# A chunked attention: its output in its own pair of PSUM banks, copied at once, and its squares summed later on ScalarE

### Which function is being tuned?

```python
def step(carry, inp):                       # one token
    Hkk, Hkv = carry
    qt, kt, vt, gt = inp
    d = jnp.exp(gt)[..., None, None]
    Hkk = d * Hkk + kt[..., :, None] * kt[..., None, :]
    Hkv = d * Hkv + kt[..., :, None] * vt[..., None, :]
    xq = qt
    for _ in range(2):
        xq = qt - 0.25 * jnp.einsum('bhk,bhkl->bhl', xq, Hkk)
    return (Hkk, Hkv), jnp.einsum('bhk,bhkv->bhv', xq, Hkv)
...
o = o * alpha[..., None]
o = o * jax.lax.rsqrt(jnp.mean(o * o, axis=-1, keepdims=True) + 1e-06) * norm_w
return o.reshape(B, T, 16 * 64) @ Wo
```

### What was edited?

The output goes to banks 6 and 5 (`o_bank`) instead of 4 and 5. The first half of the next product, in bank 4, has no wait for ScalarE any more, and the second half waits for one copy. Of the output only the copies are made at once; ScalarE squares the copies later, in the next chunk, as 16 activations of 128x64 that each also sum their row (`squares`), scaled by alpha, and takes the root. VectorE's `variance` goes from all chunks but the last, and its `factor_of_o` stands behind the masking of the second scores instead of ahead of the new keys. Before the new keys are turned into bank 6, TensorE waits for both copies. The last chunk's output is still squared and copied from PSUM. The next stage's routing, begun in the last chunk, moves from bank 6 to bank 4.

```diff
@@ -2615,6 +2615,8 @@
     o = st("o", [P, PAIRS, R, 2, HD])
     o_sq = st("o_sq", [P, PAIRS, R, 2, HD])
+    alphas = st("alphas", [P, 16])
+    var_eps = st("var_eps", [P, 1])
     o_sum = st("o_sum", [P, PAIRS, R, 2])
@@ -2628,6 +2630,7 @@
     flat = lambda t: t.rearrange("p r t -> p (r t)")
     halves = [slice(64 * half, 64 * half + 64) for half in range(2)]
+    o_bank = [k.bank[6], k.bank[5]]
 
@@ -2644,7 +2647,7 @@
     with ExitStack() as s:
         local = lambda name, shape, dt=F32: s.enter_context(nc.sbuf_tensor(k.fresh(name), shape, dt))
-        ahead = follows(k, local, later=0, norm_later=0, banks=(7, 1), centre_bank=6, bank=6)
+        ahead = follows(k, local, later=0, norm_later=0, banks=(7, 1), centre_bank=6, bank=4)
         ahead.second.bank0 = k.bank[0]
@@ -2709,7 +2712,8 @@
                     if u == 0:
                         pe.wait_ge(state_ready.sem, state_ready.at(c * 2 + (p - 2)))
-                        pe.wait_ge(o_out.sem, o_out.at(c * 2 + (p - 2)))
+                        if p == 1:
+                            pe.wait_ge(o_out.sem, o_out.at(c * 2 - 2))
                         pe.wait_ge(kv_ready.sem, kv_ready.at(c))
@@ -2725,12 +2729,14 @@
                     mm.then_inc(u_made.sem, 1)
 
-            def output_from_state(c, b):
+            def output_from_state(c, b, first):
+                if first:
+                    pe.wait_ge(state_ready.sem, state_ready.at(c * 2 + 1))
                 for p in range(PAIRS):
                     pe.wait_ge(since_ready.sem, since_ready.at(c * 6 + (4 + p)))
                     for r in range(R):
                         for half, rows in enumerate(halves):
-                            mm = pe.matmul(k.bank[4 + half][:, (p * R + r) * HD:(p * R + r + 1) * HD],
+                            mm = pe.matmul(o_bank[half][:, (p * R + r) * HD:(p * R + r + 1) * HD],
                                            x_since[rows, p, r, :], state[b][rows, p, r, 2, :],
@@ -2776,9 +2782,9 @@
             def chunk(c, b, nxt, prev):
                 product(c, b, 0)
+                pe.wait_ge(o_out.sem, o_out.at(c * 2 - 1))
                 if not nxt:
                     ahead.pe(pe, "centre")
-                pe.wait_ge(oT_ready.sem, oT_ready.at(c * 2 - 3))
                 if nxt:
@@ -2800,7 +2806,7 @@
                 if not nxt:
                     ahead.pe(pe, "logits")
-                output_from_state(c, b)
+                output_from_state(c, b, not prev)
                 if not nxt:
@@ -2835,18 +2841,34 @@
                                ACT.Copy).then_inc(gates_here.sem, 1)
 
-            def o_copies(c):
+            def o_copies(c, last=False):
 
                 act.wait_ge(o_turned.sem, o_turned.at(c * 2 - 1))
                 act.wait_ge(u_made.sem, u_made.at(c * 6 + 5))
-                for half in range(2):
+                for half in (1, 0):
                     into = lambda t: t[:, :, :, half, :].rearrange("q p r f -> q (p r) f")
-                    made = k.bank[4 + half][:, :].rearrange("q (a f) -> q a f", f=HD)
-                    act.activation(into(o_sq), made, ACT.Square)
+                    made = o_bank[half][:, :].rearrange("q (a f) -> q a f", f=HD)
+                    if last:
+                        act.activation(into(o_sq), made, ACT.Square)
                     act.activation(into(o), made, ACT.Copy).then_inc(o_out.sem, 1)
 
+            def squares(c):
+
+                act.activation(alphas[:, :], k.gates[:, bass.ds(c, 1), 0:16].rearrange("p c z -> p (c z)"), ACT.Copy)
+                act.drain()
+                for p in range(PAIRS):
+                    for r in range(R):
+                        for half in range(2):
+                            at = 8 * p + 4 * half + r
+                            alpha = alphas[:, at:at + 1]
+                            act.activation(o_sq[:, p, r, half, :], o[:, p, r, half, :], ACT.Square, scale=alpha,
+                                           accum_out=o_sum[:, p, r, half:half + 1])
+                act.drain()
+                act.activation(o_var[:, :, :, :], o_sum[:, :, :, :], ACT.Sqrt, scale=1.0 / HD,
+                               bias=var_eps[:, :]).then_inc(sd_ready.sem, 1)
+
             def deviation(c):
-                act.wait_ge(var_ready.sem, var_ready.at(c))
+                act.wait_ge(var_ready.sem, var_ready.at(0))
                 act.activation(o_var[:, :, :, :], o_var[:, :, :, :], ACT.Sqrt).then_inc(sd_ready.sem, 1)
@@ -2862,13 +2884,13 @@
                     ahead.act(act, "square")
                 if prev:
-                    deviation(c - 1)
+                    squares(c - 1)
                     if not nxt:
                         ahead.act(act, "deviation")
                     oT_copies(c - 1)
                 if not nxt:
                     ahead.act(act, "logits")
-                o_copies(c)
+                o_copies(c, not nxt)
 
@@ -2990,6 +3012,7 @@
                 dve.wait_ge(o_out.sem, o_out.at(c * 2 + 1))
                 dve.wait_ge(o_scaled.sem, o_scaled.at(c - 1))
+                dve.drain()
                 dve.tensor_reduce(o_sum[:, :, :, :].rearrange("p a r h -> p (a r h)"),
@@ -3016,16 +3039,14 @@
 
             def chunk(c, b, nxt, prev):
-                if prev:
-                    variance(c - 1)
                 next_x(c, b, 0)
-                if prev:
-                    factor_of_o(c - 1)
                 if nxt:
                     keys_values(c + 1, 1 - b)
                 else:
                     ahead.dve(dve, "invert")
                 mask_scores(c, b, 1)
+                if prev:
+                    factor_of_o(c - 1)
                 if nxt:
@@ -3044,6 +3065,7 @@
+                dve.memset(var_eps[:, :], 1e-6)
@@ -3065,7 +3087,7 @@
-              "gka_state_made": (NCH - 1) * 2, "gka_state": (NCH - 1) * 2, "gka_o_var": NCH, "gka_o_sd": NCH,
+              "gka_state_made": (NCH - 1) * 2, "gka_state": (NCH - 1) * 2, "gka_o_var": 1, "gka_o_sd": NCH,
```

### Where does the old version spend its time?

One profiled execution on the slowest core, in us unless ns is written; L12 is line 12 of the kernel. 1 busy time (PEld: TensorE's weight loads), 2 busy tenths in 40 slices (PEclk: granted clock), 3 DMA queues, 4 the chain that ended last, 5 costly groups with the idle time before them and its releaser, 6 DMA issues. The chain is left out here.

```text
span 2999.7 us, 36018 instructions
## 1 busy us (share of the span) xinstructions
PE 2774.0 (92%) x12368; PEld 1219.9 (41%) x12368; DVE 1712.2 (57%) x2790; ACT 1237.0 (41%) x2201; POOL 378.0 (13%) x406
## 2 busy tenths in 40 slices
PE   7878999997999889999999979999999979999888
PEld 3335666664444322222222224444444544444333
DVE  5667888876222688888888703233332433333555
ACT  2551111113545468888888864441010131111243
POOL 0324665540000410000000000000000000000000
PEclk9987999999999889999999989999999989999999
DMA  2234222201110221020110021013211111220000
GB/s 82 78 95 141 81 77 94 94 18 67 50 36 29 61 47 29 6 38 13 23 29 3 3 98 52 29 43 112 71 71 50 36 58 62 80 85 34 23 1 14
DMA packets 73274, 158.31 MB, mean 53 GB/s; under 512 B 12756, under 2 KB 44372, under 8 KB 70100
## 3 DMA queue, kind: packets, MB, share of 16 engines
q1 hardware_dynamic: 73132, 156.50, 16.8%
HBM read 137.40 MB, written 18.74 MB: 52 GB/s over the span
## 5 line engine op out<-in xcount | busy, mean ns | idle before, releaser
L2242 DVE TENSOR_REDUCE big<-psum 128x2 f32<-128x1024 f32 x512 | 604.0, 1221 | 76.8 <-PE psum L2071 72.8
L2204 ACT ACTIVATE probs<-psum 128x512 f32<-128x512 f32 x1024 | 553.1, 599 | 137.8 <-PE psum L2092 133.4
L2092 PE MATMUL psum<-big,k_ops 128*128 128x512 bf16 x1024 | 317.6, 387 | 8.4 <-ACT probs L2204 6.9
L795 PE MATMUL psum<-xn,big 128*128 128x512 f32 x512 | 238.4, 606 | 9.4 <-ACT probs L855 7.2
L1007 PE MATMUL psum<-big 128*128 128x512 f32 x512 | 232.3, 604 | 11.1 <-DVE big L1138 11.1
L804 PE MATMUL psum<-probs,big 128*128 128x512 f32 x512 | 229.8, 592 | 0.0
L894 DVE SCALAR_TENSOR_TENSOR weighted<-psum,big 128x512 f32<-128x512 f32 x64 | 48.0, 751 | 315.8 <-PE psum L804 292.9
L1032 PE MATMUL psum<-probs,big 128*128 128x512 f32 x512 | 222.0, 593 | 4.6 <-issue 3.6
L1021 PE MATMUL psum<-big 128*128 128x512 f32 x512 | 224.5, 594 | 0.0
L2092 PEld LDWEIGHTS psum<-big,k_ops 128*128 128x128 bf16 x1024 | 81.3, 97 | 334.9 <-ACT probs L2204 262.0
L855 ACT ACTIVATE probs<-psum,big 128x512 f32<-128x512 f32 x256 | 171.9, 687 | 82.2 <-PE psum L795 76.3
(11 more groups left out here) (441 smaller groups left out, 3470.4 us busy)
## 6 DMA issues: line engine op xcount, KB each, us to landing
big<-row_store SPq DMA_DIRECT2D x128, 512.0 KB, 4.1
big<-step_rows SPq DMA_DIRECT2D x16, 1024.0 KB, 4.5
qkv_chunks<-big SPq DMA_DIRECT2D x48, 256.0 KB, 2.3
big<-qkv_chunks SPq DMA_DIRECT2D x16, 768.0 KB, 4.5
big<-since_rows SPq DMA_DIRECT2D x32, 256.0 KB, 5.4
big<-in_L SPq DMA_DIRECT2D x1, 6224.0 KB, 17.6
big<-in_L SPq DMA_DIRECT2D x1, 4197.0 KB, 12.6
big<-q_parts SPq DMA_DIRECT2D x27, 128.0 KB
```

The lines of the kernel that those rows point to most:

```text
L795: pe.matmul(k.bank[3 + m % 3][:, :], w["we1"][:, e, c, :], xn[:, bass.ts(n, TB)], start=True, stop=True).then_inc(pre.sem, 1)
L2092: pe.matmul(k.bank[2 + m % 3][:, :], k_ops[:, g % 2, h, kt * P:(kt + 1) * P], q_ops[:, g % 2, i % QB, h, :], start=True, stop=True).then_i ...
L2204: act.activation(probs[:, kt % 2, h, :], k.bank[2 + m % 3][:, :], ACT.Exp, scale=SCALE).then_inc(expd.sem, 1)
L2242: dve.tensor_reduce(into, k.row_pair[hp].rearrange("p (h t) -> p h t", h=2), AX.X, ALU.max).then_inc(row_max.sem, 1)
```

### How long did it take before?

| what | us |
|---|---|
| median of the timed runs | 3003.71 (3002.29 to 3004.46) |
| the profiled execution's own time | 3001.5 |
| its span in the profile, first to last instruction | 2999.7 |
| TensorE busy, whole span | 2774.0 |
| VectorE busy, whole span | 1712.2 |
| ScalarE busy, whole span | 1237.0 |
| GpSimd busy, whole span | 378.0 |
| from 480 to 510 us, in the chunk loop: TensorE busy | 28.41 of 30.00 |
| the same stretch: VectorE busy | 25.43 of 30.00 |
| the same stretch: GpSimd busy | 18.19 of 30.00 |
| the same stretch: ScalarE busy | 3.67 of 30.00 |

### Did it help?

Change in run time: -1.0%.

| | before | after |
|---|---|---|
| median of four runs, us | 3004.03 (3002.29 to 3004.46) | 2972.06 (2969.63 to 2975.94) |
| ratio to the kernel before | | 0.9896, 95% interval 0.9879 to 0.9913 |
| the profiled execution's own time, us | 3001.5 | 2975.94 |

A forecast was written before the change was run, and what follows sets the result against it. The prediction took TensorE to bound the chunk loop, with its hole at the boundary. 42 us saved at 15 boundaries less 5 us in the last chunk made 37 us, hence 2967 us, range 2957 to 2985.

The forecast's parts named there:

- TensorE is what binds in the chunk loop, and the boundary holds its only hole: Chunk loop: TensorE's rows follow with hardly a hole, except between a chunk's last output matmul and the next first product.
- 2.8 us a boundary, 42 us in all: Chunk boundary, output to masked part: 4.98 us becomes 2.05 plus about 0.15 of waiting, at each of 15 boundaries.
- VectorE and ScalarE don't become the limit: Each chunk: VectorE gets nothing longer; ScalarE's squares and root take about 6.4 us, fitting with 1 us to spare.
- The last chunk loses 5 us: Last chunk: its squares precede the next stage's deviation, on which VectorE and the second masking wait, some 5 us.
- The sum, 42 - 5 = 37 us: Whole kernel: the saving at 15 boundaries less the last chunk's loss, 37 us.
- The way to slower: Every chunk: squares at 0.7 us a pair stall VectorE about 5 us at the factor; about 3025 us; slower 0.05.

### Why was the prediction right, and which term was off?

The cause of the 32 us: the output of a chunk no longer lies in the bank that the next chunk's first product writes, so TensorE doesn't stand still for ScalarE between two chunks, and its clock doesn't fall after the standstill. In 13 chunks the kernel lost 32.4 us: the standstill was 18.9 us, the low clock made the same matmuls about 11.9 us longer, and most of the remaining 1.6 us is that the product now begins before the last output matmul has ended. After the change TensorE is busy in all of those 322.06 us at a granted clock of 1.00. Moving the banks alone, with the squares left where they were, gave 2968.88 us against 3003.74; putting the one wait back into the changed kernel gave 3009.26. With the wait left in and a matmul that does nothing put into each hole, which keeps the clock up, the kernel before took 2986.4.

- **TensorE is what binds in the chunk loop, and the boundary holds its only hole: right.** It was 28.41 of 30 us busy before, and with the hole gone a chunk takes 24.77 us of nothing but TensorE.
- **2.8 us a boundary, 42 us in all: the mechanism was right, the size was off.** The measured mean is 2.43 us, 36.4 in all. The forecast took one boundary, 4.98 us from the output to the masked part, for all 15, and explained the stretched product in it (3.46 us in place of 2.05) by its wait for the second bank. That step failed. The product was long because the granted clock stood at 0.50, 1.2 GHz, after the hole, and the second bank was free more than 1 us before its half began (the copy out of it ended at 487.37, the whole product at 490.31); at five of 15 boundaries the clock stayed at 1.00, the same product took 2.0 to 2.1 us with the same wait, and the boundary 3.4 to 3.6. With the hole filled by a matmul that does nothing, the product starting hardly sooner (1.31 to 1.46 us after the output at nearly all boundaries), all products but the first took 2.0 to 2.1 us and the kernel 2986.4 us. A second, smaller miss went the other way: the 2.05 us of product and 0.15 us of waiting that were forecast for a boundary became 1.90 us, since no wait was left and the product begins 0.17 us before the output has ended.
- **VectorE and ScalarE don't become the limit: right.** The 16 squares with their read-outs came at 0.333 us each, as in another stage's rows, and the root was there 1.06 us before VectorE wanted it (forecast: 1 us).
- **The last chunk loses 5 us: right.** Its squares go ahead of the next stage's deviation, TensorE waits 4.69 us for the masked scores that come behind it, and the chunk takes 29.96 us, 5.0 more than before when the shorter boundary in it is left out of account. With the squares left in place and the banks moved it took 24.93.
- **The sum, 42 - 5 = 37 us.** It came out as 36.4 - 5.0 = 31.4 us, measured as 31.6 us at the end of the stage, and as 32.0 between the medians. The miss is the first term.
- **The way to slower**, VectorE stalled by slow squares, didn't come about: the pairs cost 0.333 us and not 0.7. Its 3025 us doesn't follow from its own terms either: 15 stalls of 5 us on top of the forecast 2967, taken in full, would have given about 3042.

The granted clock of the profile is 0.50 or 1.00 in slices that hold only one of them; 0.62 and 0.68 come from slices in which it changed. The Trainium skill, "TensorE: Matmul & The Clock Gate", section "What's actually happening", gives the same two states, 1.2 and 2.4 GHz, and the trace agrees with its 0.50 and 1.00. In its section "A second HAM failure mode: psum-queue depth-cycling" the same page of the Trainium skill tells of a kernel in which short idle times of TensorE between groups of matmuls, as it cycles through PSUM banks, made the clock go back and forth. This trace agrees: in the kernel before, the clock fell behind nine of fourteen holes of 1.2 to 1.7 us and came back each time. (At a fifteenth boundary, the first, it had been low before the hole, and it was so after the change too.)

What stays open: whether the later squares are worth having. They bring 0.5 us a chunk and lose 5.0 us in the last, and in the profiled executions the stage ends 1.0 us earlier with them; with and without them the medians are 2972.06 and 2968.88 us, with intervals that overlap. Why holes of the same length sometimes bring the low clock and sometimes don't stays open too. Taking the last chunk's squares behind the next stage's deviation wasn't tried.

### What carries over to other kernels?

Where TensorE binds and a short wait comes back in every iteration, price it in two parts, the standstill and the clock that it may cost afterwards: compare the durations of the same matmuls behind the hole and elsewhere, look at the granted clock there, and do it at several iterations, since they can differ by more than 1.5 us. Such a hole goes when the next product gets a bank that no other engine still has to empty; where that can't be had, a useless matmul in the hole can be worth it (17 us here). Work that is moved into the next iteration for its slack has to be checked in the last one, where the next stage's work stands in the same queue.

### What did the runs show of the hardware that was not expected?

- Holes of 0.82 to 1.7 us in TensorE's work were enough for the granted clock to fall to half afterwards, and not always: behind 9 of 14 holes of 1.22 to 1.70 us in the kernel before, and behind 10 of 14 holes where only the squares were deferred. There the ten holes with the low clock were of 0.82 to 0.97 us, and the last four, of 0.73 to 0.97 us, left the clock at 1.00, so the length of a hole alone doesn't decide it. (The first boundary is left out in both: its clock was at 0.50 before the hole.) That program's ten runs spread from 2987.47 to 3009.4 us, and the granted clock over their whole spans goes with it: 0.969 to 0.972 in the three quick ones, 0.963 to 0.964 in the seven others.
- The clock didn't fall where the hole was 0.36 us (the banks alone) or about 0.5 us (the hole filled by a matmul), at a clock of 1.00 over 13 chunks.
- Sixteen activations of 128x64 that also sum their row, each with its read-out of 0.187 us, went at 0.333 us each: a read-out begins at 621.66 us and the next activation at 621.76, before it has ended, so the read-out is hidden behind the next activation.
